# Unread bytes behind every run of the inputs in DRAM, in a graph layer on eight cores

## The edit

Each run of x, rows and columns gets 1,280 bytes (320 float32) behind it that nothing reads, and the gaps behind whole loads go. The access patterns of the loads become strided in DRAM; what is read and its place in SBUF stay the same, and the host fills the new layout.

```diff
-COL_GAP = 9 * R
+RUN_GAP = 320
-ROW_PITCH = P * ROW_GROUPS * R + 9 * R
+ROW_RUN = ROW_GROUPS * R + RUN_GAP
-X_PITCH = P * PAIR * BATCH * F + 5 * R
+X_RUN = PAIR * BATCH * F + RUN_GAP
@@ cols_layout
-            at += P * length + COL_GAP
+            at += P * (length + RUN_GAP)
@@ build_program
-    x = nc.dram_tensor("x", [BATCHES // PAIR, X_PITCH], FP32, kind="ExternalInput").ap()
-    rows = nc.dram_tensor("rows", [ROW_CHUNKS, ROW_PITCH], FP32, kind="ExternalInput").ap()
+    x = nc.dram_tensor("x", [BATCHES // PAIR, P, X_RUN], FP32, kind="ExternalInput").ap()
+    rows = nc.dram_tensor("rows", [ROW_CHUNKS, P, ROW_RUN], FP32, kind="ExternalInput").ap()
...
         def rows_from(chunk):
-            return rows[chunk, 0:P * ROW_GROUPS * R].rearrange("(p r) -> p r", p=P)
+            return rows[chunk, :, 0:ROW_GROUPS * R]
 
         def x_from(pair):
-            return x[pair, 0:P * PAIR * BATCH * F].rearrange("(p g f) -> p g f", p=P, g=PAIR * BATCH)
+            return x[pair, :, 0:PAIR * BATCH * F].rearrange("p (g f) -> p g f", f=F)
 
         def cols_from(t, part):
-            start = col_starts[t, part]
-            return cols[start:start + P * DEG_PARTS[t][part]].rearrange("(p w) -> p w", p=P)
+            start, length = col_starts[t, part], DEG_PARTS[t][part]
+            return cols[start:start + P * (length + RUN_GAP)].rearrange("(p w) -> p w", p=P)[:, 0:length]
```

More of the change, by code:

```diff
@@ L599, in rolled @@
             return np.concatenate([a[first:], a[:first]])
-        x_c = np.zeros((BATCHES // PAIR, X_PITCH), np.float32)
-        x_c[:, :P * PAIR * BATCH * F] = rolled(x).reshape(BATCHES // PAIR, PAIR * BATCH, P, F).transpose(0, 2, 1, 3)\
-            .reshape(BATCHES // PAIR, -1)
-        rows_c = np.zeros((ROW_CHUNKS, ROW_PITCH), np.float32)
-        rows_c[:, :P * ROW_GROUPS * R] = rolled(adj[first:end].T).reshape(ROW_CHUNKS, ROW_GROUPS, P, R)\
-            .transpose(0, 2, 1, 3).reshape(ROW_CHUNKS, -1)
+        x_c = np.zeros((BATCHES // PAIR, P, X_RUN), np.float32)
+        x_c[:, :, :PAIR * BATCH * F] = rolled(x).reshape(BATCHES // PAIR, PAIR * BATCH, P, F).transpose(0, 2, 1, 3)\
+            .reshape(BATCHES // PAIR, P, -1)
+        rows_c = np.zeros((ROW_CHUNKS, P, ROW_RUN), np.float32)
+        rows_c[:, :, :ROW_GROUPS * R] = rolled(adj[first:end].T).reshape(ROW_CHUNKS, ROW_GROUPS, P, R)\
+            .transpose(0, 2, 1, 3).reshape(ROW_CHUNKS, P, -1)
         cols_t = rolled(adj[:, first:end])[R:].T.reshape(TILES, P, OTHERS)
@@ L613 @@
                 start = col_starts[t, part]
-                cols_c[start:start + P * length] = cols_t[t, :, at:at + length].reshape(-1)
+                block = cols_c[start:start + P * (length + RUN_GAP)].reshape(P, length + RUN_GAP)
+                block[:, :length] = cols_t[t, :, at:at + length]
                 at += length
-        in_maps.append({"x": np.ascontiguousarray(x_c), "rows": np.ascontiguousarray(rows_c),
-                        "cols": np.ascontiguousarray(cols_c), "w": w, "b": b})
+        in_maps.append({"x": x_c, "rows": rows_c, "cols": cols_c, "w": w, "b": b})
     nc = build_program()
```

## The computation

```python
# x [8192, 256], adj [8192, 8192] of 0.0 and 1.0 (diagonal 1), W [256, 256], b [256], all float32
h = relu(layernorm(x, axis=-1))
A = (adj != 0).astype(float32)
hidden = h @ W + b
deg = sum(A, axis=0)                    # column sums
return x + A @ hidden / deg[:, None]
```

## The kernel as it stood

| | |
|---|---|
| time, median of 3 runs | 224.83 us |
| time of the profiled execution | 224.66 us |
| its span, slowest core (core 5) | 223.6 us |
| spans of the 8 cores | 221.4 to 223.6 us |
| granted clock, mean of each core | 0.894 to 0.912 |
| PE, DVE, ACT, POOL busy | 68%, 68%, 36%, 16% |
| DMA, mean rate over the span | 325 GB/s |
| landing of a 1,024 KB load of rows, of an 896 KB load of columns, median | 24.0 us, 17.4 us |

### Profiler output for the unedited kernel

One profiled execution on the slowest core, in us unless ns is written; L12 is line 12 of the kernel. 1 busy time (PEld: TensorE's weight loads), 2 busy tenths in 40 slices (PEclk: granted clock), 3 DMA queues, 4 the chain that ended last, 5 costly groups with the idle time before them and its releaser, 6 DMA issues.

```text
span 223.6 us, 2537 instructions; the slowest of 8 cores (221.4 to 223.6 us)
## 1 busy us (share of the span) xinstructions
PE 153.2 (68%) x688; PEld 72.0 (32%) x688; DVE 152.2 (68%) x337; ACT 81.2 (36%) x149; POOL 36.5 (16%) x23
## 2 busy tenths in 40 slices
PE   0007999999999999999699899999949700000000
PEld 0002444444444444444244344444428600000000
DVE  0357976693885865767388477975777776797554
ACT  0074652751633545145053233532050000008772
POOL 1003522303033033031203303223000000000000
PEclk9999999999999999999999999999999985555555
DMA  6999999999999999999999999999999999999994
GB/s 150 271 324 352 328 339 352 318 346 340 339 333 347 337 340 350 330 301 342 343 352 341 322 350 346 350 339 340 339 351 332 332 312 328 319 312 317 327 362 163
DMA packets 12895, 72.77 MB, mean 325 GB/s; under 512 B 1361, under 2 KB 2514, under 8 KB 7762
## 3 DMA queue, kind: packets, MB, share of 16 engines
q1 hardware_dynamic: 12736, 72.36, 96.9%
q10 hardware_dynamic: 146, 0.26, 0.4%
HBM read 71.57 MB, written 1.05 MB: 325 GB/s over the span
## 4 chain that ended last, share of the span: by engine, by line
DMA 86%; DVE 7%; issue 5%; SPq 1%; DVEq 0%
DMA adj_ring<-rows 40%; DMA adj_ring<-cols 40%; DMA h_parts<-cols 6%; DVE flags L424 2%; DVE mask L410 2%; DVE stats L377 1%; SPq L243 0%; DVE flags L519 0%; DVE flags L529 0%; DVE newt L398 0%; DVE rstd L400 0%; DVE newt L395 0%; DVE x_own L452 0%; SPq L255 0%; DVEq L372 0%
## 5 line engine op out<-in xcount | busy, mean ns | idle before, releaser
L559 PE MATMUL ps_z<-mask,h_parts 128*128 128x512 fp8e5 x512 | 118.5, 385 | 0.7 <-POOL h_parts L284 0.7
L559 PEld LDWEIGHTS ps_z<-mask,h_parts 128*128 128x128 f16 x512 | 50.7, 99 | 64.0 <-issue 5.4
L410 DVE TENSOR_SCALAR mask<-adj_ring 128x2048 uint8<-128x2048 f32 x32 | 45.6, 1426 | 28.6 <-DMA adj_ring<-rows 28.5
L424 DVE TENSOR_SCALAR_CACHE_REDUCE flags<-adj_ring 128x1792 uint8<-128x1792 f32 x24 | 48.5, 2020 | 13.9 <-DMA adj_ring<-cols 13.4
L284 POOL TENSOR_TENSOR h_parts<-h_full,h_parts 128x1024 f16<-128x1024 f32 x16 | 35.7, 2234 | 117.6 <-ACT h_parts L313 117.6
L548 PE MATMUL ps_count<-mask,ones 128*128 128x512 fp8e5 x128 | 33.7, 386 | 20.4 <-DVE mask L410 20.2
L302 ACT ACTIVATE h_full<-x_ring,shift,rstd 128x256 f32<-128x256 f32 x56 | 29.1, 591 | 38.0 <-DVE shift L403 38.0
L351 ACT ACTIVATE own_flags<-mask 128x896 bf16<-128x896 fp8e5 (+1 forms) x15 | 14.1, 938 | 37.8 <-DVE mask L464 36.1
L548 PEld LDWEIGHTS ps_count<-mask,ones 128*128 128x128 f16 x128 | 12.3, 98 | 36.2 <-issue 22.3
L377 DVE BATCH_NORM_STATS2 stats<-x_ring 128x6 f32<-128x256 f32 x56 | 19.6, 413 | 0.0
L313 ACT ACTIVATE h_parts<-h_full 128x1024 f16<-128x1024 f32 x16 | 16.9, 1058 | 1.9
(11 more groups left out here) (32 smaller groups left out, 48.8 us busy)
## 6 DMA issues: line engine op xcount, KB each, us to landing
adj_ring<-rows SPq DMA_DIRECT2D x32, 1024.0 KB, 24.0
adj_ring<-cols SPq DMA_DIRECT2D x24, 896.0 KB, 17.4
x_ring<-x SPq DMA_DIRECT2D x7, 1024.0 KB, 25.5
adj_ring<-cols SPq DMA_DIRECT2D x8, 448.0 KB, 6.4
h_parts<-cols SPq DMA_DIRECT2D x6, 448.0 KB, 7.1
x_own<-x SPq DMA_DIRECT2D x1, 1024.0 KB, 7.8
out<-x_own SPq DMA_DIRECT2D x1, 768.0 KB, 5.6
h_parts<-cols SPq DMA_DIRECT2D x1, 384.0 KB, 6.6
```

Of the source, the lines that this page charges most:

```text
L410: nc.vector.tensor_scalar(mask[:, g:g + ROW_GROUPS, :].rearrange("p g r -> p (g r)"), adj_ring[:, n % SLOTS, 0:ROW_GROUPS * R], 0.0, float ...
L424: nc.vector.tensor_scalar(flags[:, i % 2, 0:length], adj_ring[:, n % SLOTS, 0:length], 0.0, None, ALU.not_equal, ALU.add, accum_out=deg_pa ...
L559: last = nc.tensor.matmul(ps_z[fh][ih][:, :], h_part[:, h_slot(g), fh * P:(fh + 1) * P], moving(g, ih), start=(g == 0 and h_part is h_hi), ...
```

## Forecast, written ahead of the run

The prediction took DMA to bound the kernel almost everywhere; 224.8 us less 2.0 us for a 1% higher rate gave 222.8 us, range 218.5 to 229.0 us, with chance 0.46 of being faster by over 0.3%.

## Measured

Slower: a run takes 0.52% more time than it did.

| | before | after |
|---|---|---|
| median, 22 runs each | 224.56 us | 225.65 us |
| ratio after / before | | 1.0052 (95% interval 1.0038 to 1.0067) |
| the profiled execution | 224.66 us | 226.48 us |
| its span, slowest core | 223.6 us (core 5) | 225.4 us (core 3) |
| spans of the 8 cores | 221.4 to 223.6 us | 222.1 to 225.4 us |

The changed kernel is slower by 0.5%, 1.1 us. The forecast was 222.8 us and faster.

A forecast was written before the change was run, and what follows sets the result against it.

The forecast's parts named there:

- That DMA sets the time: Whole kernel: DMA bounds it almost everywhere; the chain that ended last is 86% DMA, packets fill 96.9% of the engines' span.
- That no packet or byte changes: All loads: the change removes no byte and no packet, as a run is one packet already; only addresses move.
- That the rate depends on addresses, and rises 1%,: Bulk, 10 to 193 us: new addresses take about a seventh of 13 us of room, 1% of the rate, 2 us.
- That starts at multiples of one power of two collide: Loads: runs whose starts no longer share one power of two collide a little less often among 16 engines and 8 cores.
- That the start, the last flags and the end stay as they are: Outside the bulk: the start, the last flags and the store keep their times, with no term in the sum.
- The strongest way to the other side: Bulk: non-contiguous loads off the 512-byte grid get 330 for 338 GB/s, adding 4.4 us, 229 us; chance of slower 0.33.

## Review

### Why the prediction was wrong

The main cause of the measured outcome is the gap between the runs of a load. The kernel was slower with that gap whatever was done to the gaps behind whole loads, the other half of the change: with those kept, adding 1,280 bytes behind each run took the time from 1 to 1.0106 of the kernel before (1.0071 to 1.0141); with them dropped, from 1.0016 (0.9994 to 1.0037) to 1.0052 (1.0038 to 1.0067). In three layouts with contiguous loads the time was 0.9987, 1 and 1.0016; with 1,280, 1,536, 1,792 and 2,048 bytes behind each run it was 1.0052, 1.0019, 1.0042 and 1.0047 (each known to about 0.25%, the first to 0.15%). Only the 1,536-byte gap can't be told from no loss. Dropping the gaps behind whole loads, with no gap between runs, has no loss in the metric that can be told, but the mean span of the eight cores grew from 222.4 to 223.0 us with it, so a part of the 1.1 us, about 0.3 us by the slowest cores' spans, can be its share.

- **That DMA sets the time** held: the chain that ended last is 87% DMA after, 86% before.
- **That no packet or byte changes** held: 12,895 packets and 72.77 MB in both.
- **That the rate depends on addresses, and rises 1%,** is the step that failed. The forecast took the 362 GB/s of a core in its last stage, against 338 in the bulk, for room that addresses could open, and a seventh of it, 2 us, for the gain. No row stood behind the seventh. From 10 to 193 us the rate came out at 337 GB/s where it was 338, and over eight layouts on grids of 256 bytes or coarser the mean from 10 to 80 us stayed at 335 to 338. None of the eight layouts tried beyond the original is shown to be faster. That the last stage is faster because the other cores are ending, as the forecast had it, is not shown either: from 216 to 218 us of its own span each of the eight cores of the kernel before got 371 to 387 GB/s. On cores 0 and 6:

```profile
216.00:218.00 2.00, 0.00 (x0) 0.00 (x0) 0.75 (x2) 1.47 (x3) 0.00 (x0) 0.50 1.06 382
...
216.00:218.00 2.00, 0.00 (x0) 0.00 (x0) 1.12 (x2) 1.81 (x4) 0.00 (x0) 0.50 1.06 373
```

Why these last microseconds are faster stays open. The Trainium skill's HBM Reference, section Specifications (TRN2), says that the two cores of a memory domain share 716 GB/s, 358 GB/s each; the measured bulk of 338 GB/s is an estimated 94% of that share, and by that rule there was little for a new layout to win. The bulk agrees with it; the last 2 us are above it.
- **That starts at multiples of one power of two collide** was the reason given for the rise, and no run bears it out. The Trainium skill's DMA: Bandwidth & Descriptors, section Latency and other measured facts, has such a loss at far larger row pitches, 207 GB/s at 512 KiB but 164 at 2 MiB and 103 at 4 MiB, and padding by 4 KiB as its cure; no run here has such a pitch. The pitch before is 8 KiB or less and in no layout above 10 KiB, the runs get 337 GB/s without padding, and padding lowered it or left it.
- **That the start, the last flags and the end stay as they are** missed as well. In the profiled executions the mean core is 0.3 us behind at 193 us and 1.0 us behind at 205 us, and the mean idle time of an engine between these two is 0.62 us in place of 0.01. In that stage the queue may be only five small loads ahead and waits for complete loads, each as late as the slowest of its 16 engines. The slowest core was already 1.6 us behind when its first such wait ended, so how much of the loss arises there is not shown.
- **The strongest way to the other side**, that a load in pieces, with starts off the 512-byte grid, costs the memory more, had the sign and, in its first half, the cause: loads are no longer contiguous. Its size was too large: 4.4 us forecast, 1.1 us measured, as it put the loss on the rate of the bulk. Its second half, starts off the 512-byte grid, is refuted: contiguous loads moved up by 256 bytes took 0.9987 of before, and a 2,048-byte gap with all starts on the grid took 1.0047.

What stays open: why a gap between runs costs time and leaves the engines of a core idle for longer (0.35 to 0.85 us from 10 to 193 us in six layouts with such gaps, 0.04 to 0.13 us in three without); why gaps behind runs and behind whole loads together cost 1.0106, where dropping the second halves the loss; why the mean core is slower without the gaps behind whole loads; and how much of the loss goes through the waits on complete loads. With these waits taken out both layouts took 1.0032 of the kernel before. That fits the waits being the way, but both ratios are uncertain by 0.25%, the changed kernel itself did not get faster (225.63 us against 225.65), and the mean span of its eight cores stayed 0.6 us above the other layout's (223.5 against 222.9 us). The time between a load's first and last landing could not settle it: one and the same layout showed 4.0 and 4.8 us in two executions.

### What to carry to other kernels

In this kernel, with the DMA engines full and all cores streaming, padding between the runs of contiguous loads saved nothing and cost some tenths of a per cent; try it elsewhere before you count on it. A faster last stage is no proof of room in the bulk: look at the same stage of every core first. Where a queue is held to a few loads ahead and waits for complete ones, a load is as late as its slowest engine, and unevenness can show up there as idle engines. And look at the mean of the cores beside the slowest: a change can move one and hide in the other.

### What the runs showed of the hardware

- Run starts on a grid of 64 bytes cost more than a gap alone did: with 1,344 bytes behind each run the rate from 10 to 80 us was 332 GB/s, against 335 to 337 with 1,280 to 2,048 bytes, and the time 1.0121 of before, against 1.0019 to 1.0052. The Trainium skill's DMA: Bandwidth & Descriptors, section How a descriptor splits into AXI transactions, says that reads are made in pieces of 256 bytes that start on 256-byte boundaries, so that a run that starts elsewhere needs one piece more. The rate, about 1% lower, agrees with it in sign; an estimate from that rule is 33 pieces for 32 in three of four runs of 8 KB, 2.3%.
- Among the 8,192-byte packets from 20 to 190 us about two thirds took 307 to 312 ns, some 26.5 GB/s for one engine, and the mean was 384 ns before and 380 after: an engine is at one pace for two thirds of its packets and held up in the rest. The shorter mean with gaps between runs did not make the kernel faster, as the engines were idle for longer between them (0.85 us in place of 0.04 from 10 to 193 us).
- The waits that hold the queue to five small loads ahead are worth 0.3% to the kernel before (1.0032 without them, 1.0007 to 1.0058), although a core has less in at 205 us with them (67.35 MB against 67.58). With them the last small loads took 1.8 us from the first to the last engine's landing, without them about 3.2 us; whether that is why they help was not tried.
- With no gap behind whole loads or runs the eight cores took 223.0 us on the mean (12 runs), against 222.4 us with 36,864 or 20,480 bytes behind each load (86 runs), while the slowest core grew by 0.3 us only.
